# Attention mask on two 64-column tiles of TensorE, and loops written out, in a cross-attention and mixture-of-experts kernel

**Trace summary.** How to read it: one execution, slowest core, us unless ns; L and a number is a source line. 1 busy time by engine, 2 the same in 40 slices (tenths; PEclk the granted TensorE clock), 3 DMA queues, 4 the chain that set the end, 5 groups by cost and what they waited for, 6 DMA issues and landing times.

```text
span 3038.9 us, 78659 instructions
## 1 busy us (share of the span) xinstructions
PE 2914.1 (96%) x26306; PEld 2316.1 (76%) x26306; DVE 2053.5 (68%) x5399; ACT 1759.6 (58%) x4355; POOL 1468.4 (48%) x1867
## 2 busy tenths in 40 slices
PE   5789999999999999959999999999999999999998
PEld 4678988988988898846767676777767676767676
DVE  4568888888888888746565666666565756566664
ACT  3578888888888888844444444444444444444443
POOL 2356666666666666643424343343434243433333
PEclk8899999999999999979999999999999999999999
DMA  7862222222222222223535344353535353444433
GB/s 277 280 222 86 86 86 85 78 79 81 80 78 72 73 70 76 70 85 65 112 80 105 85 87 103 72 118 69 121 66 118 69 107 83 100 90 82 108 70 44
DMA packets 427426, 297.72 MB, mean 98 GB/s; under 512 B 265814, under 2 KB 366456, under 8 KB 427364
## 3 DMA queue, kind: packets, MB, share of 16 engines
q1 hardware_dynamic: 347412, 186.07, 23.3%
q0 software_dynamic: 57856, 67.12, 12.7%
q10 hardware_dynamic: 22096, 43.75, 4.0%
HBM read 122.24 MB, written 134.74 MB: 85 GB/s over the span
## 4 chain that ended last, share of the span: by engine, by line
PE 84%; issue 4%; DVE 4%; POOL 2%; SPq 2%; DMA 2%; ACT 1%; POOLq 0%; ACTq 0%; DVEq 0%
PE ps_s L726 10%; PE ps_s L728 10%; PE ps_s L727 10%; PE ps_v L782 6%; PE ps_t L728 5%; PE ps_t L727 5%; PE ps_t L726 5%; PE ps_s L755 5%; PE ps_t L767 4%; PE ps_v L727 2%; PE ps_v L726 2%; PE ps_v L728 2%; SPq L380 2%; PE ps_c L726 2%; PE ps_c L727 2%
## 5 line engine op out<-in xcount | busy, mean ns | idle before, releaser
L673 ACT ACTIVATE sb_g<-ps_s,sb_b1e 128x512 f32<-128x512 f32 (+1 forms) x768 | 458.4, 601 | 364.4 <-PE ps_s L728 359.4
L514 POOL TENSOR_TENSOR sb_spare<-sb_spare 1x1 f32<-1x1 f32 x320 | 178.7, 558 | 982.2 <-ACT sb_y L683 982.2
L549 ACT ACTIVATE sb_ex<-ps_s,sb_mn 128x77 f32<-128x77 f32 x2048 | 467.6, 340 | 168.0 <-DVE sb_mn L1000 168.0
L726 PE MATMUL ps_s<-sb_xT,sb_w_hi 128*128 128x512 f16 (+1 forms) x1536 | 519.8, 338 | 29.5 <-DMA sb_xT<-slot_table 19.0
L515 POOL DMA_INDIRECT out_x<-sb_y,sb_toki x320 | 500.6, 1564 | 60.8 <-issue 60.8
L727 PE MATMUL ps_s<-sb_xT,sb_w_hi 128*128 128x512 f16 (+1 forms) x1536 | 518.1, 337 | 0.0
L728 PE MATMUL ps_s<-sb_xT,sb_w_lo 128*128 128x512 f16 (+1 forms) x1536 | 518.1, 337 | 0.0
L683 ACT ACTIVATE sb_y<-sb_z,sb_eww 128x256 f32<-128x256 f32 x320 | 162.4, 508 | 590.0 <-DVE sb_z L1223 590.0
L1212 DVE TENSOR_TENSOR sb_h_lo<-sb_g,sb_h_hi 128x512 f16<-128x512 f32 (+1 forms) x768 | 450.6, 587 | 26.4
L434 POOL TENSOR_TENSOR sb_pg<-sb_ex,sb_gp 128x616 f32<-128x616 f32 x256 | 355.2, 1388 | 191.7 <-DVE sb_idx L1172 144.9
L727 PE MATMUL ps_t<-sb_w_lo,sb_h_hi 128*128 128x256 f16 x1536 | 418.7, 273 | 0.0
(11 more groups left out here) (175 smaller groups left out, 7054.3 us busy)
## 6 DMA issues: line engine op xcount, KB each, us to landing
slot_table<-sb_h_lo ACTq DMA_DIRECT2D x20, 2072.0 KB, 9.0
sb_w1st<-in_w SPq DMA_DIRECT2D x32, 1024.0 KB, 5.6
sb_w2st<-in_w SPq DMA_DIRECT2D x32, 1024.0 KB, 5.9
sb_xin<-in_x SPq DMA_DIRECT2D x64, 256.0 KB
sb_res<-in_x SPq DMA_DIRECT2D x64, 256.0 KB, 3.1
out_x<-sb_x SPq DMA_DIRECT2D x64, 256.0 KB, 2.1
sb_kblk<-sb_kc SPq DMA_DIRECT2D x512, 9.6 KB, 1.9
out_x<-sb_y,sb_toki POOLq DMA_INDIRECT x320, 4.2
```

Source lines behind the costliest of these rows:

```text
L549: ins = act.activation(ex[:, j % 2, SK * h:SK * h + SK], ps_s[:, h // HB, SK * (h % HB):SK * (h % HB) + SK], ACT.Exp, bias=mn[:, j % 2, h: ...
L673: act.activation(g32[:, f % 2, 0:n], up_bank(f)[:, 0:n], ACT.Gelu, bias=b1e[:, par, f:f + 1], scale=1.0 / WS).then_inc(gelu_done, 1)
L726: pe.matmul(o, a_hi, b_hi, start=first, stop=False)
```

**Old kernel.**

- time, median of 3 (lowest to highest): 3039.71 us (3039.12 to 3045.68)
- the profiled execution's own time: 3040.76 us
- its span: 3038.9 us
- granted TensorE clock, mean: 0.983
- busy: TensorE, VectorE, ScalarE, GpSimd: 96%, 68%, 58%, 48%
- instructions: 78659
- mask products (L755): 1024, 226.5 us of busy time, 303 ns mean

**Computes.**

```python
x = x + attention(layernorm(x), ctx, ctx, group_prob, mask)   # heads of 16
    # logits = q k^T / 4 + (1 - mask) * -1e9 ; softmax ; * group_prob ; @ v ; @ wo + bo
x = x + moe(layernorm(x))
    # gate -> top 2 of 32 experts, at most 1229 rows each, in order of arrival
    # ye = gelu(xe @ w1 + b1) @ w2 + b2 ; weighted sum of a row's two experts
```

**Patch.** The mask is loaded a second time, so that partitions 0 to 63 and 64 to 127 both hold it, with the 128 rows of a tile as two blocks of 64. The mask becomes one tensor (0 or -32768) in place of two. The diagonal matrix becomes 128 x 64: its upper 64 rows hold the high factor and its lower 64 the low one, so that one product adds both parts. Each product covers 64 rows of the scores, and there are two, one writing PSUM partitions 0 to 63 and one 64 to 127. All loops over batches and experts are written out on every engine. An expert's transposed rows are loaded in three parts, each with a semaphore of its own, and the small words go ahead of them from the second expert on. On GpSimd, one multiplication by the group probabilities moves ahead of the waits for the scatter.

```diff
+ROW_GROUPS = [(0, 512), (512, 512), (1024, ROWS - 1024)]
...
-        diag16 = sb("diag16", [P, P], F16)
+        diag16 = sb("diag16", [P, P // 2], F16)
...
-        mask_in = sb("mask_in", [P, 2, TT, SK], I32)
+        mask_in = sb("mask_in", [P, 2, 2, TT, SK], I32)
...
-        mask_d = io["mask"].rearrange("b (p t) k -> b p t k", t=TT)
+        mask_d = io["mask"].rearrange("b (f p t) k -> b p f t k", f=2, t=TT)
...
         def steps(eng, one_step):
 
-            for s in range(FIRST):
-                one_step(Batch(s // 2, s % 2))
-            with eng.Fori(FIRST // 2, LAST // 2) as pair:
-                for odd in range(2):
-                    one_step(Batch(pair, odd))
-            for s in range(LAST, LAST + LAG):
+            for s in range(LAST + LAG):
                 one_step(Batch(s // 2, s % 2))
...
-                    sp.dma_start(mask_in[:, b.par, :, :], mask_d[b.n]).then_inc(x_loaded[b.par], 16)
+                    for m in range(2):
+                        sp.dma_start(mask_in[P // 2 * m:P // 2 * (m + 1), b.par, :, :, :], mask_d[b.n]).then_inc(x_loaded[b.par], 16)
...
+            def load_rows(e, g):
+                s0, n = ROW_GROUPS[g]
                 if after(e):
...
+                    sp.wait_ge(up_done, (len(GROUPS) * (e - 1) + g + 1) * FC)
+                sp.dma_start_transpose(out=xT[:, :, s0:s0 + n], in_=rows_d[e][s0:s0 + n, 0:2 * D]).then_inc(xT_loaded[g], 16)
+
+            for e in range(E):
+                if e == 0:
+                    load_rows(0, 0)
+                    sp.dma_start(words[:, :, :], words_d[0][:, :, D:RW]).then_inc(words_loaded, 16)
+                    load_rows(0, 1)
+                    load_rows(0, 2)
+                    continue
...
                 sp.dma_start(words[:, :, :], words_d[e][:, :, D:RW]).then_inc(words_loaded, 16)
-
-                sp.dma_start_transpose(out=xT[:, :, :], in_=rows_d[e][:, 0:2 * D]).then_inc(xT_loaded, 16)
-
-            load_expert(0)
-            load_expert(1)
-            with sp.Fori(2, E) as e:
-                load_expert(e)
+                for g in range(len(GROUPS)):
+                    load_rows(e, g)
...
-                    pool.tensor_scalar(neg[:, a.par, 0, :, :], mask_in[:, a.par, :, :], -1.0, MASK_HI, ALU.add, ALU.mult)
-                    pool.tensor_scalar(neg[:, a.par, 1, :, :], mask_in[:, a.par, :, :], -1.0, MASK_LO, ALU.add,
+                    pool.tensor_scalar(neg[:, a.par, :, :, :].rearrange("p f t k -> p (f t k)"),
+                                       mask_in[:, a.par, :, :, :].rearrange("p f t k -> p (f t k)"), -1.0, MASK_SCALE, ALU.add,
                                        ALU.mult).then_inc(neg_done, 1)
...
-                    for m in range(2):
-
-                        ins = pe.matmul(o.rearrange("p (h k) -> p h k", h=HB), diag16[:, :],
-                                        bcast(neg[:, b.par, m, t, :], 1, HB), start=False, stop=(m == 1))
+                    for f in range(2):
+                        of = ps_s[P // 2 * f:P // 2 * (f + 1), n, 0:HB * SK]
+                        ins = pe.matmul(of.rearrange("p (h k) -> p h k", h=HB), diag16[:, :],
+                                        bcast(neg[:, b.par, f, t, :], 1, HB), start=False, stop=True)
...
-            one_expert(0, 0)
-            one_expert(1, 1)
-            with pe.Fori(1, E // 2) as pair:
-                for par in range(2):
-                    one_expert(2 * pair + par, par)
+            for e in range(E):
+                one_expert(e, e % 2)
...
-            dve.tensor_scalar(diag16[:, :], ident, -MASK_SCALE, None, ALU.mult)
+            dve.tensor_scalar(diag16[0:P // 2, :], cst[0:P // 2, C_ID:C_ID + P // 2], -MASK_HI, None, ALU.mult)
+            dve.tensor_scalar(diag16[P // 2:P, :], cst[P // 2:P, C_ID + P // 2:C_ID + P], -MASK_LO, None, ALU.mult)
```

More of the change, by code:

```diff
@@ L275, in moe_kernel @@
         w1h_done, w1l_done, w2h_done, w2l_done = sem("w1h_done"), sem("w1l_done"), sem("w2h_done"), sem("w2l_done")
-        xT_loaded, toki_done = sem("xT_loaded"), sem("toki_done")
+        xT_loaded, toki_done = [sem(f"xT_loaded{g}") for g in range(len(GROUPS))], sem("toki_done")
         ew_done, eww_done, b2x_done, b1e_done = sem("ew_done"), sem("eww_done"), sem("b2x_done"), sem("b1e_done")
@@ L388, in _ @@
                 sp.wait_ge(x1_stored[par], 16 * NB // 2)
-            def load_expert(e):
+            def load_rows(e, g):
+                s0, n = ROW_GROUPS[g]
                 if after(e):
[L392 to L398, removed]
-                sp.dma_start(words[:, :, :], words_d[e][:, :, D:RW]).then_inc(words_loaded, 16)
-                sp.dma_start_transpose(out=xT[:, :, :], in_=rows_d[e][:, 0:2 * D]).then_inc(xT_loaded, 16)
-            load_expert(0)
-            load_expert(1)
-            with sp.Fori(2, E) as e:
-                load_expert(e)
+                    sp.wait_ge(up_done, (len(GROUPS) * (e - 1) + g + 1) * FC)
[7 more added lines that the diff above has]
+                    continue
+                sp.wait_ge(w1l_done, e)
+                sp.dma_start(w1st[:, :, :], w1_d[e]).then_inc(w1_loaded, 16)
+                sp.wait_ge(w2l_done, e)
+                sp.wait_ge(eww_done, e)
+                sp.dma_start(w2st[:, :, :], w2_d[e]).then_inc(w2_loaded, 16)
+                sp.dma_start(b2in[:, :], b2_d[e]).then_inc(b2_loaded, 16)
+                sp.dma_start(words[:, :, :], words_d[e][:, :, D:RW]).then_inc(words_loaded, 16)
+                for g in range(len(GROUPS)):
+                    load_rows(e, g)
             for i in range(NY):
@@ L447, in one_step @@
                 a, b, c, d, e = s, s.back(1), s.back(3), s.back(4), s.back(5)
+                group_probs(b, -1)
                 if e.exists():
@@ L459, in one_step @@
                     pool.wait_ge(tok_done, e.n + 1)
-                group_probs(b, -1)
                 if e.exists():
@@ L492, in one_step @@
                 if a.exists():
-                    pool.wait_ge(x_loaded[a.par], 48 * (a.pair + 1))
+                    pool.wait_ge(x_loaded[a.par], 64 * (a.pair + 1))
                     if after(UNITS * (a.n - 1)):
@@ L525, in one_expert @@
                     add_tile(e, par, j)
-            one_expert(0, 0)
-            one_expert(1, 1)
-            with pool.Fori(1, E // 2) as pair:
-                for par in range(2):
-                    one_expert(2 * pair + par, par)
+            for e in range(E):
+                one_expert(e, e % 2)
         @block.scalar
@@ L712, in _ @@
             high_w2(0, 0)
[L713 to L719, removed]
+            for e in range(E):
+                one_expert(e, e % 2, e + 1 < E)
         @block.tensor
@@ L803, in one_step @@
                 if a.exists():
-                    pe.wait_ge(x_loaded[a.par], 48 * (a.pair + 1))
+                    pe.wait_ge(x_loaded[a.par], 64 * (a.pair + 1))
                     if after(a.n):
@@ L913, in up @@
                     pe.wait_ge(w1l_done, e + 1)
-                    pe.wait_ge(xT_loaded, 16 * (e + 1))
+                pe.wait_ge(xT_loaded[g], 16 * (e + 1))
                 for f in range(FC):
@@ L1036, in stats_x @@
                 if a.exists():
-                    dve.wait_ge(x_loaded[a.par], 48 * (a.pair + 1))
+                    dve.wait_ge(x_loaded[a.par], 64 * (a.pair + 1))
                     if after(a.n):
@@ L1179, in split_w1 @@
                 dve.scalar_tensor_tensor(w1_lo[:, par, :, :], w1st[:, :, :], WS, w1_hi[:, par, :, :], ALU.mult, ALU.subtract).then_inc(w1l_done, 1)
-                dve.tensor_scalar(b1e[:, par, :], b1T[:, bass.ds(e, 1), :].rearrange("p a f -> p (a f)"), 1.0, None, ALU.mult).then_inc(b1e_done, 1)
+                dve.tensor_scalar(b1e[:, par, :], b1T[:, e, :], 1.0, None, ALU.mult).then_inc(b1e_done, 1)
             def split_w2(e, par):
@@ L1194, in weights_of_rows @@
                 dve.tensor_copy(toki[:, par, :], words[:, :, 0]).then_inc(toki_done, 1)
-                dve.tensor_scalar(ew[:, 0, :], words[:, :, 2], cst[:, bass.ds(e + C_E, 1)], 1.0 / WS, ALU.is_equal, ALU.mult)
+                dve.tensor_scalar(ew[:, 0, :], words[:, :, 2], cst[:, C_E + e:C_E + e + 1], 1.0 / WS, ALU.is_equal, ALU.mult)
                 dve.tensor_scalar(ew[:, 1, :], words[:, :, 1], 1.0, None, ALU.add)
```

**Effect.** Run time went up by 1.9%.

The changed kernel takes 3099.49 us (median; 3096.42 to 3101.74) beside 3040.96 us for the kernel before: 58.5 us more, a ratio of 1.0191 with a 95% interval of 1.0179 to 1.0203. The profiled execution took 3098.3 us, with a span of 3096.5 us and a mean granted TensorE clock of 0.984 (0.983 before), so the clock is not where the time went.

A forecast was written before the change was run, and what follows sets the result against it. The prediction took TensorE to bound both the attention loop and the experts. Its sum was 3040 - 58 (mask pairs) + 8 (second mask transfer) - 4 (rows in parts) = 2986 us, range 2945 to 3110.

The forecast's parts named there:

- TensorE bounds the attention stage: Attention loop: TensorE is busy 396 of 400 us, so what is taken off it there shortens the end.
- The two 64-column products stream together: Mask products in 512 attention half units: each pair gives back 0.13 us, 67 us in all, counted as 58.
- The way to end slower: Attention half units: TensorE empties at each tile shape change, about 0.16 us each, +97 us, about 3141 us; one chance in three.
- The second mask transfer costs 8 us at the start: Start, SyncE's queue: the mask comes by two transfers, issuing one takes about 1.4 us, some six steps cost +8 us.
- The first load of the experts' rows in parts saves 4 us: Before the experts' first product: loading transposed rows in three parts shrinks the 7.43 us by about 4.
- Writing out the loops wins back almost nothing: Attention and expert loops: writing them out has almost no idle TensorE time to win back; no term in the sum.

**Why the prediction was wrong.**

The prediction was 2986 us, faster; measured were 3099.49 us, 58.5 us slower than before. The main cause is the change of column width on TensorE. At each step from 128-column products to 64-column ones and back, the next weights are loaded only when the product ahead is almost over, and with two such changes in each of 512 half units this costs more than the shared stream gives. With the mask part alone (two mask transfers, the 128x64 diagonal, two 64-column products per half unit) put into the old kernel it took 3092.54 us, 51.5 us more; with the mask part alone taken out of the new one, 3049.64 us; and with the same 64-column products reordered so that half as many changes remain, 3047.72 us, 51.8 us less than the new kernel.

- **TensorE bounds the attention stage, so what is taken off it or put on it shows at the end.** This held. With the mask part alone, a step of the attention pipeline (one batch) went from 19.3 to 20.2 us; the 56 steps after the start took 50 us longer together, and the kernel 51.5.
- **The two 64-column products stream together and give back 0.13 us per pair, 58 us in all.** The step that failed. They do stream together: the second begins 3 to 4 ns after the first, and the pair's records span 0.33 us. But the 58 us never showed, because the sum took the pair as if it stood among products of its own width and put the change of width at nothing. The pair begins 0.23 us after the product ahead, 0.10 later than without the change of width, and the next product begins 0.26 us after the pair and not 0.13. A half unit, 0.65 us before, took 0.75.
- **The way to end slower: TensorE empties at each change of tile shape, +97 us, 3141 us, one chance in three.** This is what happened, in kind. Its size was the overlap of neighbouring records, 0.16 us per change; measured are 0.10 on entry and about 0.13 on exit (0.26 less the 0.13 of a shared stream), as the next product begins some 0.07 us before the record ahead of it ends. Two things were not in it. In three of a step's four units the fp32 products of probabilities and values follow, whose weights were loaded ahead before; they now take 0.10 us longer to their successor (1.05 to 1.15 us). In the fourth unit TensorE had waited 0.2 us for VectorE, and the delay went into that wait (12.9 us of such waits in the kernel before, 0.7 after). How much of the price is the emptying and how much the late weight load, no run separates. The Trainium skill, page "TensorEngine Tiling (Array Packing)", Key Properties, states that changing the tiling mode drains the engine and that different tiles can execute in parallel. This case's trace agrees with both, as far as records with modelled ends show it: 0.23 us in place of 0.13 at the change, 0.33 us for a pair.
- **The second mask transfer costs 8 us at the start, as issuing is on the chain there.** This did not come: with the mask part alone, TensorE's eighth group of row transposes began 0.5 us later than before (200.95 and 200.41 us from the span's start). The issues on the chain at 1.4 us each are those of the spread keys; that they were on it did not mean that one issue more of the mask lengthened each step.
- **The first load of the experts' rows in parts saves 4 us.** It fell from 7.43 to 4.50 us, 2.9 saved.
- **Writing out the loops wins back almost nothing.** True of idle time, but the rest of the change is not neutral: all of it without the mask part (loops written out, rows in parts, the earlier GpSimd multiplication) took 3049.64 us, 8.6 us more than before (ratio 1.0028, interval 1.0019 to 1.0038), although it has the 2.9 us of the shorter load. TensorE waited for the spread keys 26 times there, 46.6 us in all; 9 times and 36.9 us in the old kernel; and 9 times with the mask part alone. In the 950 us from 300 to 1250 us, inside the attention loop, the kernel before shows no packet on the queues of the kind "instruction" (queue, kind: packets, MB, share of 16 engines):

```profile
q1 hardware_dynamic: 70952, 54.03, 20.9%
q0 software_dynamic: 9428, 20.48, 5.9%
```

The kernel with the loops written out and the old mask part shows 157 there:

```profile
q1 hardware_dynamic: 70203, 53.26, 20.2%
q0 software_dynamic: 9312, 20.38, 5.9%
q8 instruction: 87, 1.43, 0.6%
q14 instruction: 70, 0.57, 0.2%
```

The trace ties the waits to these packets in time. After the start, an instruction packet of queue 8 (16 KB, about 1.0 us each) began between 9 and 10.8 us into 18 of this kernel's 55 steps, just as the keys of the step were being loaded. TensorE waited for the keys in all 18, 9.8 us in total; in the other 37 steps it waited 5 times, 0.6 us in total. In the changed kernel the count is 19 of 22 such steps, and 1 of the other 33. So the likeliest cause is that the packets delay the small transfers of keys. No run isolated it, as the load of rows in parts and the earlier GpSimd multiplication are in that kernel too.

**What to carry to other kernels.**

A column tile is worth what it saves less two changes of width, here about 0.23 us for going in and out, more before fp32 weights; so a single pair of 308 columns, which saves 0.13 us, does not pay, and two pairs in one stay came out about even (3047.72 us beside 3049.64 without the narrow products). Whether longer stays win was not run. Group the narrow products, as the reordering that won back 51.8 us did, or keep one width throughout. When a trace has no row of the mode that a change brings in, price it as the records allow (a product's record less its spacing), and put that in the sum unless something shows that it overlaps.

**What the runs showed of the hardware.**

- Within one width a weight load runs during the product before it (load at 750.21, its product at 750.34 us); from 128 to 64 columns, load and product begin together (750.56 and 750.57), after 0.25 us without any load, and on the way back again (750.82 and 750.83).
- Two products on the two 64-column tiles begin 3 to 4 ns apart and span 0.33 us together, where one 128-column product of 308 columns spans 0.29.
- Both 64-column weight loads of a pair take 0.11 us together, as much as one of 128 columns (0.10).
- A hardware loop of two long steps ran for 950 us without an instruction packet; written out, the same stretch had 157 packets (2.0 MB), and the steps in which a 16 KB packet began while the keys were loaded were the ones with waits for the keys (18 of 18, beside 5 of 37).
